# Attention output projection with the weights held still in two parts and its result transposed

**Profile.** How to read it: one execution, slowest core, us unless ns; L and a number is a source line. 1 busy time by engine, 2 the same in 40 slices (tenths; PEclk the granted TensorE clock), 3 DMA queues, 4 the chain that set the end, 5 groups by cost and what they waited for, 6 DMA issues and landing times.

```text
span 196.5 us, 4167 instructions
## 1 busy us (share of the span) xinstructions
PE 186.5 (95%) x1261; PEld 146.7 (75%) x1262; DVE 166.1 (85%) x495; ACT 136.3 (69%) x377; POOL 65.1 (33%) x161
## 2 busy tenths in 40 slices
PE   7999999899799999999999999999999999998970
PEld 2688879878678696967778696968778696967750
DVE  6688599878998898989897997989897898988685
ACT  2723440176998877979797987979697977978440
POOL 7250922210371325025222603342161306021243
PEclk9979999999999999999999999999999999999996
DMA  4849900000010282074119204620930281010003
GB/s 129 239 95 307 327 5 0 0 3 2 0 43 18 72 255 55 7 174 153 55 48 272 62 5 125 202 57 8 240 114 27 70 255 58 5 53 3 0 0 107
DMA packets 20243, 17.94 MB, mean 91 GB/s; under 512 B 5877, under 2 KB 16254, under 8 KB 20222
## 3 DMA queue, kind: packets, MB, share of 16 engines
q1 hardware_dynamic: 19422, 17.29, 30.3%
q10 hardware_dynamic: 800, 0.39, 0.7%
HBM read 16.93 MB, written 0.75 MB: 90 GB/s over the span
## 4 chain that ended last, share of the span: by engine, by line
PE 91%; DVE 4%; ACT 2%; issue 1%; DVEq 0%; ACTq 0%
PE bank L921 72%; PE bank L1099 17%; ACT hidden L572 1%; DVE neg_s L812 1%; ACT q_both L540 1%; DVE stats L850 1%; PE bank L941 0%; PE bank L1016 0%; DVE x_sb L874 0%; PE bank L1164 0%; PE bank L1040 0%; DVE xn L862 0%; DVE xnT_lo L751 0%; ACT xnT_hi L528 0%; DVE probsT L266 0%
## 5 line engine op out<-in xcount | busy, mean ns | idle before, releaser
L572 ACT ACTIVATE hidden<-neg_s,neg_max 128x512 f32<-128x512 f32 (+3 forms) x128 | 71.0, 555 | 17.2 <-DVE neg_max L812 15.3
L812 DVE CUSTOM_DVE_ANT_0 neg_s<-bank,bias_sb,neg_null_now 128x512 f32<-128x512 f32 (+3 forms) x128 | 65.7, 546 | 12.4 <-PE bank L921 11.9
L1099 PE MATMUL bank<-ident,hidden 128*128 128x128 f32 x320 | 48.6, 275 | 0.1
L921 PE MATMUL bank<-k_hi,q_both 128*128 128x512 f32 (+3 forms) x128 | 45.4, 360 | 2.0 <-DVE q_both L745 1.1
L1099 PEld LDWEIGHTS bank<-ident,hidden 128*128 128x128 f32 x320 | 36.5, 141 | 2.7 <-issue 0.4
L921 PE MATMUL bank<-probsT,v_sb 128*64 128x256 f32 (+3 forms) x264 | 38.0, 431 | 0.0
L921 PE MATMUL bank<-k_lo,q_one 65*128 65x512 f32 (+3 forms) x128 | 37.6, 324 | 0.0
L921 PEld LDWEIGHTS bank<-k_hi,q_both 128*128 128x128 f32 x128 | 24.2, 189 | 10.1 <-issue 5.4
L264 ACT ACTIVATE probsT<-bank 128x512 f32<-128x512 f32 x40 | 23.6, 589 | 8.7 <-PE bank L1099 8.4
L921 PEld LDWEIGHTS bank<-probsT,v_sb 128*64 128x64 f32 x264 | 16.4, 136 | 17.2 <-issue 15.4
L266 DVE COPY probsT<-bank 128x512 f32<-128x512 f32 x40 | 27.5, 687 | 1.3 <-PE bank L1099 0.6
(11 more groups left out here) (150 smaller groups left out, 236.9 us busy)
## 6 DMA issues: line engine op xcount, KB each, us to landing
bias_sb<-fside_16xSxS_dram SPq DMA_DIRECT2D x8, 512.0 KB, 5.4
inv_wide<-inv_dram SPq DMA_DIRECT2D x28, 128.0 KB, 2.9
bias_sb<-fside_16xSxS_dram SPq DMA_DIRECT2D x8, 384.0 KB, 4.6
bias_sb<-fside_16xSxS_dram SPq DMA_DIRECT2D x8, 256.0 KB, 4.0
bias_sb<-fside_16xSxS_dram SPq DMA_DIRECT2D x8, 128.0 KB, 3.0
wq_sb<-L_cond_Wq_dram SPq DMA_DIRECT2D x1, 512.0 KB, 3.5
wo_sb<-L_cond_Wo_dram SPq DMA_DIRECT2D x1, 512.0 KB, 8.2
out_dram<-x_sb SPq DMA_DIRECT2D x3, 128.0 KB, 1.8
```

What stands on the lines that cost most here:

```text
L572: nc.scalar.activation(probs[:, b, h, at_t[t]:at_t[t] + w], neg_s[:, (b + i) % 2, off:off + w], ACT.Exp, bias=neg_max[:, b, h * QT + t:h * ...
L812: nc.vector.tensor_tensor_reduce(out=neg_s[:, (b + i) % 2, off:off + w], in0=S_BANK[(b + i) % 2][:, off:off + w], in1=bias_sb[:, par, h, a ...
L921: return nc.tensor.matmul(o, a, b, start=start, stop=stop, skip_group_check=loose)
L1099: last = nc.tensor.transpose(T_BANK[(b + i) % 2][:, cols(c)], probs[:, b, h, at:at + P], ident[:])
```

**Timings so far.**

| | before |
|---|---|
| median of 3 runs | 197.98 us (197.8 to 198.24) |
| the profiled execution | 198.35 us, span 196.5 us |
| TensorE (PE) busy | 186.5 us, 95% |
| TensorE weight loads (PEld) busy | 146.7 us, 75% |
| VectorE (DVE) busy | 166.1 us, 85% |
| ScalarE (ACT) busy | 136.3 us, 69% |
| GpSimd (POOL) busy | 65.1 us, 33% |
| chain that ended last | PE 91%, DVE 4%, ACT 2% |
| projection, wo_sb and headsT, 16 times | 17.1 us of PE |

**Reference program.**

```python
x = x + moe(x, cond)                                  # L0, residual
xn = layernorm(x, g_in)
q = (xn @ Wq).reshape(b, n, 16, 64) * 64 ** -0.5
k, v = split(xn @ Wkv)                                # one head, a null key and value put in front
sim = q @ k.T + bias                                  # bias (16, 512, 512); causal and key masks
out = softmax(sim) @ v                                # b, n, 16 * 64
out = layernorm(out @ Wo, g_out)                      # Wo (1024, 128): the projection of this change
x = x + out
```

**Patch.** The output weights are split once, by GpSimd, into a high and a low part of the type fp32r. In each group GpSimd also splits headsT into two parts, ahead of the q_one copies. The projection becomes three products with the weights stationary and 512 tokens streaming; its result in PSUM is channels by tokens. It is made in slot 0, three groups after its heads, and the last of them in slot 4 of the last group. The value of the null key is added later: as a bias, when ScalarE copies the transposed sums to SBUF. TensorE turns these back with eight transposes, and the last two projections are made as before on top of them. Six matmuls on zeros stand where two matmuls started the sum before.

```diff
--- before.py
+++ after.py
@@ -31,6 +31,7 @@
     SHARED = EP
     WARM = 9
     WARM_TOKENS = 2
+    WARM_PASSAGE = 6
     TINY = 2.0 ** -126
     NEG = -1.0e30
     EPS = 1e-5
@@ -166,6 +167,12 @@
         inv_dram = nc.dram_tensor("inv_dram", [B, 32, P // 32, 32], f32, kind="Internal").ap()
         inv_wide = sb("inv_wide", [P, B, S])
         headsT = sb("headsT", [P, T])
+        headsT_hi = sb("headsT_hi", [P, T], f32r)
+        headsT_lo = sb("headsT_lo", [P, T], f32r)
+        wo_hi = sb("wo_hi", [P, PAIRS * C], f32r)
+        wo_lo = sb("wo_lo", [P, PAIRS * C], f32r)
+        null_col = sb("null_col", [C, 1])
+        madeT = xT
         normed, result = xn, x_sb
 
         bank = [ctx.enter_context(nc.psum_tensor(f"bank{i}", [P, S], f32)) for i in range(8)]
@@ -201,6 +208,8 @@
         neg_ok, evac_v, inv_ok, head_ok, result_ok = sems("neg_ok evac_v inv_ok head_ok result_ok")
         centre_ok = sem("centre_ok")
         turned_ok, first_ok = sems("turned_ok first_ok")
+        heads_hi_ok, heads_lo_ok, wo_hi_ok, wo_lo_ok = sems("heads_hi_ok heads_lo_ok wo_hi_ok wo_lo_ok")
+        null_col_ok, madeT_ok = sems("null_col_ok madeT_ok")
 
         q_ps, qhi_ok, qlo_ok, qone_ok = sems("q_ps qhi_ok qlo_ok qone_ok", B)
 
@@ -420,6 +429,7 @@
             pool.tensor_copy(vw_hi[:], vw[:]).then_inc(vw_step, 1)
             pool.wait_ge(vw_step, 4)
             pool.tensor_tensor(vw_lo[:], vw[:], vw_hi[:].bitcast(f32), ALU.subtract).then_inc(wkv_split_ok, 1)
+            pool.tensor_copy(wo_hi[:], wo_sb[:]).then_inc(wo_hi_ok, 1)
             for q in range(2):
                 rstd_of(q + 1, slice(q * QT // 2, (q + 1) * QT // 2))
 
@@ -431,6 +441,8 @@
 
             for q in range(2, 4):
                 rstd_of(q + 1, slice(q * QT // 2, (q + 1) * QT // 2))
+            pool.wait_ge(wo_hi_ok, 1)
+            pool.tensor_tensor(wo_lo[:], wo_sb[:], wo_hi[:].bitcast(f32), ALU.subtract).then_inc(wo_lo_ok, 1)
             first_null(0)
             first_null(1)
 
@@ -455,6 +467,17 @@
                     pool.tensor_copy(inv_rep[:].rearrange("p t (h d) -> p h t d", h=2),
                                      inv_sum[:, b, 0:R].rearrange("p (h t) -> p h t", h=2).unsqueeze(3).broadcast_to([P, 2, QT, D])).then_inc(inv_rep_ok, 1)
 
+            def split_heads(p, b):
+
+                n = ordinal(p, b)
+                pool.wait_ge(head_ok, n + 1)
+                if n >= B:
+                    pool.wait_ge(wo_ps, n - B + 1)
+                pool.tensor_copy(headsT_hi[:, half(b)], headsT[:, half(b)]).then_inc(heads_hi_ok, 1)
+                pool.wait_ge(heads_hi_ok, n + 1)
+                pool.tensor_tensor(headsT_lo[:, half(b)], headsT[:, half(b)], headsT_hi[:, half(b)].bitcast(f32),
+                                   ALU.subtract).then_inc(heads_lo_ok, 1)
+
             def queries_one(p, b):
 
                 for h in range(2):
@@ -474,6 +497,8 @@
                         split_wq(p + 2, par)
                     if b == 1 and p + 1 < PAIRS:
                         causal(1 - par, j + par)
+                    if back(p, b, 2):
+                        split_heads(*back(p, b, 2))
                     if following(p, b):
                         queries_one(*following(p, b))
                     inverses(p, b)
@@ -583,6 +608,11 @@
 
                 act.wait_ge(gap_ok, ordinal(p, b) + 1)
                 nc.scalar.activation(null_exp[:, b, :], null_gap[:, b, :], ACT.Exp).then_inc(nexp_ok, 1)
+
+            def made_turnable(b):
+
+                act.wait_ge(wo_ps, ordinal(PAIRS - 2, b) + 1)
+                nc.scalar.activation(madeT[:, half(b)], F_BANK[b][:], ACT.Identity, bias=null_col[:, 0:1]).then_inc(madeT_ok, 1)
 
             def body(p, par, j):
                 for b in range(B):
@@ -599,6 +629,14 @@
                         if (p, b) == (0, 0):
                             if i == 2:
                                 keys_hi(1, bank[2])
+                        if (p, b, i) == (0, 1, 0):
+                            act.wait_ge(fin_start, 1)
+                            nc.scalar.activation(null_col[:], F_BANK[0][:, 0:1], ACT.Copy).then_inc(null_col_ok, 1)
+                            act.wait_ge(null_col_ok, 1)
+                        if (p, b, i) == (PAIRS - 1, B - 1, 2):
+                            made_turnable(0)
+                        if (p, b, i) == (PAIRS, 0, 0):
+                            made_turnable(1)
                         done = lagged(p, b, i, LAG)
                         if done and (done[1] + done[2]) % 2 == 0:
                             evacuate(act, *done)
@@ -831,6 +869,7 @@
                 own = slice(part * S // 2, (part + 1) * S // 2)
                 dve.wait_ge(pv_ps, len(PIECES) * ordinal(p, b) + 1 + part)
                 dve.wait_ge(wide_ok, B)
+                dve.wait_ge(heads_lo_ok, ordinal(p, b) - B + 1)
                 nc.vector.tensor_tensor(headsT[:, b * S + own.start:b * S + own.stop], LAST_BANK[part][:, own],
                                         inv_wide[:, b, own], ALU.mult).then_inc(head_ok, 1)
 
@@ -841,6 +880,8 @@
                     dve.wait_ge(inv_in[b], 32 * p + 32)
                 else:
                     dve.wait_ge(wide_ok, b + 1)
+                if p > 0:
+                    dve.wait_ge(heads_lo_ok, ordinal(p, b) - B + 1)
                 nc.vector.tensor_tensor(headsT[:, half(b)], PV_BANK[:], inv_wide[:, b, :], ALU.mult).then_inc(head_ok, 1)
 
             def last_stats(n, tiles_n, projected):
@@ -1070,9 +1111,8 @@
             pe.wait_ge(x1_ok, 2 * B)
             pe.wait_ge(wo_sum_ok, 1)
             pe.wait_ge(ld["null_v"], 48)
-            for n in range(B):
-                mm(F_BANK[n][:].rearrange("p (u c) -> p u c", c=C), null_v_col[:, 0:1].broadcast_to([P, P]),
-                   wo_sum[:].unsqueeze(1).broadcast_to([P, QT, C]), True, False, loose=True).then_inc(fin_start, 1)
+            mm(F_BANK[0][:, 0:1], wo_sum[:], null_v_col[:, 0:1]).then_inc(fin_start, 1)
+            keep_warm(WARM_PASSAGE, F_BANK[1])
 
             def scores(p, b, i):
 
@@ -1166,6 +1206,27 @@
 
             def project(p, b):
 
+                n = ordinal(p, b)
+                pe.wait_ge(heads_lo_ok, n + 1)
+                if n == 0:
+                    pe.wait_ge(wo_lo_ok, 1)
+                    pe.wait_ge(null_col_ok, 1)
+                to, own = F_BANK[b][:], bass.ds(p * C, C)
+                mm(to, wo_hi[:, own], headsT_hi[:, half(b)], p == 0, False, loose=True)
+                mm(to, wo_lo[:, own], headsT_hi[:, half(b)], False, False, loose=True)
+                mm(to, wo_hi[:, own], headsT_lo[:, half(b)], False, True, loose=True).then_inc(wo_ps, 1)
+
+            def turn_made():
+
+                pe.wait_ge(madeT_ok, B)
+                for u in range(QT):
+                    for b in range(B):
+                        nc.tensor.matmul(made(b, u), madeT[:, cols(b * QT + u)], ident[:], start=b == 0 and u % 2 == 0, stop=False,
+                                         is_transpose=True, skip_group_check=True)
+
+            def project_first_batch():
+
+                p, b = PAIRS - 1, 0
                 pe.wait_ge(head_ok, ordinal(p, b) + 1)
                 for u in range(QT):
                     last = mm(made(b, u), headsT[:, cols(b * QT + u)], wo_sb[:, bass.ds(p * C, C)],
@@ -1198,7 +1259,10 @@
                             scores(p, b, i)
                         done = lagged(p, b, i, LAG)
                         drain = p == PAIRS
-                        if i == 3 and two and not drain:
+                        three_back = back(p, b, 3)
+                        if i == 0 and three_back and not drain:
+                            project(*three_back)
+                        if (p, b, i) == (PAIRS - 1, B - 1, SLOTS - 1):
                             project(*two)
                         if (p, b) == (0, 0):
                             second_batch(i)
@@ -1212,7 +1276,8 @@
                             for piece in range(len(PIECES)):
                                 weigh_values(*one, piece)
                         if drain and (b, i) == (0, 1):
-                            project(*two)
+                            turn_made()
+                            project_first_batch()
                         if drain and (b, i) == (0, 4):
                             weigh_last(0)
                             weigh_last(1)
```

**Forecast.** TensorE was taken to bound the kernel, with the chain of waits on it for 91% of the span. The loss was summed as 8.4 + 0.6 + 1.1 - 1.0 = 9.1 us, giving 207.0 us, range 202.5 to 210 us.

**After the run.** The changed kernel takes 217.91 us (median of 4, 217.41 to 218.98) against 198.1 us before on the same chip: a ratio of 1.10, with a 95% interval from 1.0963 to 1.1038. It is slower by 19.8 us; in the profiled executions the span grew by 19.2 us, from 196.5 to 215.7 us.

The account below looks back on a forecast made before the run.

Parts of the forecast that it names:

- The split leaves a stall of 1.4 us in each of six pairs, 8.4 us: Second batch's groups, GpSimd: 2.0 us of split between causal fill and q_one casts, less 0.6 us slack, delays next first scores.
- The projection's new place holds the bias back by 0.1 us a pair, 0.6 us: Between the scores of slots 0 and 1: may delay VectorE's slot 1, the inverse and hence the bias load.
- The drain gains 1.1 us: At the kernel's end: eight added transposes lengthen the drain's TensorE chain by 1.09 us.
- Groups without a fill give back 1 us: Groups without a causal fill: they return about 1 us, subtracted from the predicted loss.
- TensorE frees at most 4 us: Projection in 14 groups: three split products replace eight passes, freeing 0.2 to 0.4 us each, at most some 4 us.
- the 0.4 us of the forecast: Upper end of TensorE's saving per group: eight passes of 1.05 us against three products of about 0.67 us.
- The strongest way to a faster kernel: Early bias lets GpSimd absorb the split; TensorE's saving rules, 4 us less 1.1 us: about 195 us; chance of faster 0.11.

**Why the prediction was wrong.**

The direction was right, slower, and so was the main mechanism, GpSimd's split; the size was not. 207.0 us with a range up to 210 us was forecast, 217.91 us were measured. The forecast took a late bias load for almost nothing, and it was nearly as dear as the split's own stall.

The main cause is GpSimd's split of the scaled heads, a copy of 0.61 us and a subtraction of 1.28 us in 14 groups, in a place where GpSimd was already just in time. Taken out of the changed kernel alone it gives back 13.5 of the 19.8 us (204.41 us); added alone to the kernel before it costs 10.1 us (208.9 us against 198.81 us). Each pair of heads is a ring, counted here from its first scores on TensorE, with the fill GpSimd's pass over the causal part of the next pair's bias: first scores, row sums, inverse, bias load, causal fill, split, q_one copies, next first scores. Whatever is put into the ring, or delays a link of it, moves the next pair, and the load of its bias with it.

Step by step:

- *The split leaves a stall of 1.4 us in each of six pairs, 8.4 us.* Right: from the start of the fill to the next first scores a pair took 3.39 us before and 4.79 us after, 1.40 us more, 8.4 us in six pairs. That the number fits so well is in part luck: the split put 1.9 us into the row and not 2.0, and the slack was 0.5 us and not 0.6 (without the split the row takes 2.88 us when nothing else waits).
- *The projection's new place holds the bias back by 0.1 us a pair, 0.6 us.* This is the step that failed: the term for the late bias was far too small. The fill started 1.22 us later in a pair, 7.3 us in all. 3.1 us of that came with later inverses. The place of the projection itself costs 0.4 us and not 0.1: in the pairs 2 to 4 VectorE's slot 1 began 2.4 us after the first scores in place of 2.0, waiting for the scores behind the projection, and the inverses were stored 0.4 us later. Slot 1 was as late with the heads' split removed, and not with the split added alone to the kernel before. In the pair after the longest idle stretch, where TensorE ran on half its clock, the inverses came 1.9 us later. The other 4.2 us came on the queue that reloads the inverses and then issues the bias: the issue of its four loads took up to 4.14 us in place of 2.12 us. With the heads' split removed the fill still came 5.2 us later in six pairs, so the split isn't needed for most of this. That the late bias matters is shown: with the loads issued ahead of the inverses, and nothing else changed, the kernel took 206.59 us, 11.3 us less. Why the issue took longer in the later pairs is open; it did so without the split as well (up to 4.11 us), and not with the loads issued early (1.9 us).
- *The drain gains 1.1 us.* Too small: pair 7 and the end took 2.0 us more. Eight transposes take some 0.9 us of this, from 203.00 to 203.88; ahead of them the last transposed projection, in the last slot of the last group, waits 0.57 us for its split, and with the heads' split removed this part took 0.75 us less. The rest is open. TensorE's timeline in the changed kernel:

```profile
198.43 0.50 PE L962 MATMUL bank<-headsT_hi,wo_hi 128*128 128x512 f32 x1 [0.57 <-POOL headsT_lo L478]
...
203.00 1.04 PE L1224 MATMUL bank<-ident,xT 128*128 128x128 f32 x8
```

- *Groups without a fill give back 1 us; TensorE frees at most 4 us.* Neither came: groups without a fill took 8.83 to 8.86 us in four of six pairs, against 8.79 us in five of six before. (0.2 to 0.4 us in each of 14 groups would be up to 5.6 us and not 4; this bound did not enter the sum.) The three products do follow one another as forecast, as TensorE's timeline in the changed kernel shows:

```profile
109.22 0.40 PE L962 MATMUL bank<-headsT_hi,wo_hi 128*128 128x512 f32 x1
109.46 0.40 PE L962 MATMUL bank<-headsT_hi,wo_lo 128*128 128x512 f32 x1
109.69 0.40 PE L962 MATMUL bank<-headsT_lo,wo_hi 128*128 128x512 f32 x1
109.93 0.60 PE L1139 MATMUL bank<-ident,hidden 128*128 128x128 f32 x4
```

From 109.22 to 109.93, where the next transposes begin, they take 0.71 us. The old projection, measured in the same way, took 0.89 us, from 98.90 to the next transposes in the kernel before:

```profile
98.90 1.05 PE L921 MATMUL bank<-wo_sb,headsT 128*128 128x128 f32 x8
99.79 0.60 PE L1099 MATMUL bank<-ident,hidden 128*128 128x128 f32 x4
```

So the products free 0.18 us in a group, 2.5 us in 14; the 0.4 us of the forecast set the eight passes' 1.05 us, which overlap what follows, against the new products' pace. And in slot 0 they stand ahead of scores that VectorE soon needs, and the lead is given back in waits for VectorE and ScalarE. With the split removed and the bias early a pair took 17.81 us, against 17.67 us before, so the saving was worth nothing in this order. In their old slot the new products were not run.
- *Missing from the sum: the start.* While GpSimd subtracts the weights' parts, for 2.35 us, VectorE's scaling of two token tiles took 2.62 us in place of 0.60 us. With that subtraction moved behind the first null copy the scaling took 0.60 us again and pair 1 began 2.1 us earlier. Against the kernel before the loss was 1.5 us.

8.4 + 7.3 + 2.0 + 1.5 is 19.2 us, the growth of the span. The strongest way to a faster kernel, that GpSimd absorbs the split once the bias is early, was run as well: it did so in part, and the kernel still took 206.59 us. With the split removed and the bias issued early it took 202.18 us, so 15.7 of the 19.8 us are these two together; they overlap, as each alone gives back 13.5 and 11.3 us.

**What to carry to other kernels.**

An engine that is busy for a third of the span can still set the pace, if its work lies in one row between a load and the next step of the busiest engine: read what it does in the last microseconds ahead of that step, and the slack there, not its share. Where a group's result starts the load for the next group, take the loop as a whole, as a delay anywhere comes back in each round. And a cheaper product can bring nothing where another engine waits for what stands behind it: here it took 0.18 us less in each group, and the pair was 0.14 us longer.

**What the runs showed of the hardware.**

VectorE stood still beside a GpSimd instruction that had begun just before: two scalings of 128x128 fp32 in SBUF, begun at 39.93 us, took 2.62 us together and ended just after GpSimd's subtraction, which ran from 39.87 for 2.35 us. They took 0.60 us when the subtraction was moved elsewhere, where it took 2.38 us. The Trainium skill, "SBUF — State Buffer", section "Who interferes with whom", says that a VectorE copy or scaling can need the ports that it shares with GpSimd, and that whichever instruction begins first then keeps them for its whole length. The traces agree, with these numbers.

After TensorE's longest idle stretch, 3.98 us, the granted clock was down. The changed kernel in that stretch and in the next (PEclk is the column behind the engines):

```profile
137.00:141.00 4.00, 0.14 (x2) 0.00 (x0) 0.64 (x3) 0.90 (x4) 3.78 (x7) 0.99 0.15 44
141.00:143.40 2.40, 2.28 (x6) 1.74 (x7) 1.05 (x3) 0.00 (x0) 0.42 (x3) 0.50 0.00 0
```

0.50 is the lower of the two levels, 1.2 GHz, and a k_lo product of 512 columns took 0.63 us there in place of 0.40 us. VectorE's slot 1 began 1.5 us later in this pair than in its neighbours. After the other five stretches, of 1.35 to 2.56 us, the slices of the page show no such fall. The Trainium skill, "TensorE: Matmul & The Clock Gate", section "What's actually happening", describes the lower level as the state of an idle engine; for the stretch of 3.98 us the trace agrees. The length of the last stretch alone does not decide it, though: with the weights' low part made later, the clock was at 0.50 from 100 to 102 us, behind a stretch of 2.59 us, and with the split behind the q_one copies it was at 0.50 from 140 to 142 us, behind two waits of 0.84 and 1.27 us with two products between them.
